# Moving the fourth GRU step of the last ten node blocks between the edge levels of a two-layer graph network

## The edit

The last ten blocks (39 to 48; `KEPT` = 39) stop after their third step in the dense part. Their fourth step, the residual and the norm are done later as 20 units of 512 nodes: four in front of each of the edge levels 0, 1 and 2, and eight in front of level 3. A unit loads its rows of `tx[3]` and `tx[0]`, turns the former, copies them to a state buffer with VectorE, does a GRU step without edges on the half banks that the edge groups use, turns the result back, adds, norms and stores. The dense turns with three steps have an order of their own. The edge gathers have 16 buffers in place of 4, and the scatters of the last level stand behind all of its gathers in GpSimd's queue.

```diff
+    IDLE = (4, 4, 4, 8)
+    NU = sum(IDLE)
+    KEPT = D - NU // 2
...
+    STEP = {}
+    for d in range(D + 1):
+        for s in range(4):
+            if d < D if s % 2 == 0 else 1 <= d <= (D if s == 1 else KEPT):
+                STEP[d, s] = len(STEP)
+    DENSE = len(STEP)
...
+    ORDER = []
+    for l in range(LEVELS):
+        ORDER += [(None, u) for u in range(sum(IDLE[:l]), sum(IDLE[:l + 1]))]
+        ORDER += [(l, g) for g in range(NG)]
...
-        xsE = [b[:, s * JE:(s + 1) * JE, :] for b in (xs, xd) for s in range(2)]
+        xsE = [b[:, s * JE:(s + 1) * JE, :] for b in (xs, xd, zD, mTr, xTr, xdd, hTr0, hTr1) for s in range(2)]
+        RING = len(xsE)
+        x3U = [b[:, s * JE:(s + 1) * JE, :] for b in xr for s in range(2)]
+        hU = [x1T[:, s * GS:(s + 1) * GS] for s in range(2)]
+        vU = [b[:, s * JE:(s + 1) * JE, :] for b in [z1, xn, xf] + vO + stg[1:] for s in range(2)]
...
# sync engine, behind its dense loop
+            for u in range(4):
+                load_unit(u)
+            for q, (l, g) in enumerate(ORDER):
+                for u in range(4, NU):
+                    if AT[None, u] == q + 4 or q == 0 and AT[None, u] < 4:
+                        load_unit(u)
...
# GpSimd, edge levels
                 for g in range(NG):
-                    q = l * NG + g
-                    if q >= 4:
-                        pool.wait_ge(me_filled, q - 3)
-                    gather(xsE[q % 4], tx[l][:, :], idxX, g * JE, blocks_e(g), g_edge[q % 4])
-                    if l == LEVELS - 1 and g >= 11:
-                        scatter(g - 11)
-            for g in range(NG - 11, NG):
+                    n = l * NG + g
+                    if n >= RING:
+                        m = n - RING
+                        pool.wait_ge(me_filled, AT[m // NG, m % NG] + 1)
...
+                    gather(xsE[n % RING], tx[l][:, :], idxX, g * JE, blocks_e(g), g_edge[n % RING])
+            for g in range(NG):
                 scatter(g)
...
# TensorE, dense turns without a fourth step
+            for d in range(KEPT + 1, D + 2):
+                even, odd = d < D, d <= D
+                h, h2 = hT[d % 2], hT[(d - 1) % 2]
+                if even:
+                    pe.wait_ge(x1_ready, d + 1)
+                    reset(d, 0, x1T)
...
+                if odd:
+                    reset(d, 1, h2)
...
+                if odd:
+                    new(d, 1, h2)
+                    update(d, 1, h2)
...
+                if even:
+                    reset(d, 2, h)
+                    new(d, 2, h)
...
# TensorE, edge levels
+            rows_in(0)
+            rows_in(1)
+            for q, (l, g) in enumerate(ORDER):
+                a, w, h = q % 2, width(q), state(q)
...
+                if m is None:
+                    nc.tensor.matmul(U[0][:, bank], whT[:, 0:P], h, start=True, stop=True).then_inc(r_filled, 1)
+                else:
+                    nc.tensor.matmul(U[0][:, bank], whT[:, 0:P], h, start=True, stop=False)
+                    nc.tensor.matmul(U[0][:, bank], wlT[:, l, 0:P], m, start=False, stop=True).then_inc(r_filled, 1)
...
+                if q:
+                    rows_of(q - 1)
+                if q + 2 < len(ORDER):
+                    rows_in(q + 2)
+            rows_of(len(ORDER) - 1)
...
# VectorE, edge levels
+                if l is None:
+                    before = [p for p in range(q % 2, q, 2) if ORDER[p][0] is None]
+                    if before:
+                        dve.wait_ge(te_filled, before[-1] + 1)
+                    else:
+                        dve.wait_ge(h_ready, DENSE)
+                    V.tensor_copy(hU[a], MG[:, a * 512:a * 512 + w]).then_inc(scan_ready, 1)
+                    return
```

More of the change, by code:

```diff
@@ L226, in gcn_resnorm_ggnn_resnorm @@
         eps_G, rstd_G, nmr_G = sem("eps_ready_G"), sem("rstd_ready_G"), sem("nmr_ready_G")
[L228 to L233, removed]
+        BE = []
+        for l, sizes in ((None, [4, 4, 4, 4, 4]), (LEVELS - 1, [4, 4, 4, 4, 4, 3, 2])):
+            first = 0
+            for n in sizes:
+                BE.append([AT[l, k] for k in range(first, first + n)])
+                first += n
+        BLOCKS = 4 * JE
+        assert sum(BE, []) == LAST
+        NORMED = {}
+        for batch in BE:
+            for q in batch:
+                NORMED[max([batch[-1] + 3] + [p + 1 for p in NORMED])] = q
+        stE_ = sb("stE", [P, BLOCKS, 6])
+        agE = sb("agE", [P, BLOCKS, 2])
+        sdE = sb("sdE", [P, BLOCKS])
+        rsE = [sb(f"rsE{i}", [P, BLOCKS]) for i in range(2)]
+        nmE = [sb(f"nmE{i}", [P, BLOCKS]) for i in range(2)]
         def bank(name):
@@ L291, in gcn_resnorm_ggnn_resnorm @@
         st_out = [sem(f"st_out{i}") for i in range(3)]
-        g_xs = [sem("g_xs0"), sem("g_xs1")]
+        g_xs = [sem(f"g_xs{i}") for i in range(3)]
         g_xd = [sem("g_xd0"), sem("g_xd1")]
@@ L322, in gcn_resnorm_ggnn_resnorm @@
         hE_ready = sem("hE_ready")
-        g_edge = [sem(f"g_edge{i}") for i in range(4)]
+        g_edge = [sem(f"g_edge{i}") for i in range(RING)]
+        ld_unit = [sem(f"ld_unit{i}") for i in range(4)]
+        st_unit = [sem(f"st_unit{i}") for i in range(4)]
         me_filled = sem("me_filled")
@@ L366, in stage, with staged_by, first_gathered, edge_gathered @@
             return 1 + 3 * (d - 1) + (1, 0, 2)[k - 1]
+        def staged_by(n):
+            return 16 * (n // 2 + 1)
         STAGED = 3 * D
[L370 to L376, removed]
+        def first_gathered(i, sides=2):
+            return 16 * sum(blocks_c(p) for p in range(i % sides, i + 1, sides))
+        def edge_gathered(n):
+            return 16 * sum(blocks_e(p % NG) for p in range(n % RING, n + 1, RING))
         @block.sync
@@ new lines, in store_unit @@
+            def store_unit(q):
+                u = ORDER[q][1]
+                sp.wait_ge(oE_ready, PLACE[q] + 1)
+                if u >= 4:
+                    sp.wait_ge(st_unit[u % 4], 16 * (u // 4))
+                sp.dma_start(unit_rows(out, u), vU[u % len(vU)][:, :, :]).then_inc(st_unit[u % 4], 16)
+            for u in range(4):
[4 more added lines that the diff above has]
+                        load_unit(u)
+                if l == LEVELS - 1:
+                    for a in ((0, 1) if g == 0 else (g + 1,) if g + 1 < NG else ()):
+                        if a >= 2:
+                            sp.wait_ge(vE_ready, PLACE[AT[l, a - 2]] + 1)
+                        else:
+                            sp.wait_ge(g_ready, NC)
+                            sp.wait_ge(st_xn0, 16 * NC)
+                        sp.dma_start(xnE[a % 2][:, 0:blocks_e(a), :],
+                                     edge_rows(tx[0], N, a * JE, blocks_e(a))).then_inc(ld_xnE[a % 2], 16)
+                if q and ORDER[q - 1][0] in range(LEVELS - 1):
+                    m, p = ORDER[q - 1]
+                    n = m * NG + p
+                    sp.wait_ge(ee_ready, n + 1)
+                    sp.dma_start(edge_rows(tx[m + 1], N, p * JE, blocks_e(p)),
+                                 stE[n % 2][:, 0:blocks_e(p), :]).then_inc(st_edge[n % 2], 16)
+                if ORDER[NORMED.get(q - 1, -1)][0] is None:
+                    store_unit(NORMED[q - 1])
@@ L507, in _ @@
             for a in range(3):
-                sp.wait_ge(st_out[a], 16 * ((D + 2 - a) // 3))
+                sp.wait_ge(st_out[a], 16 * ((KEPT + 2 - a) // 3))
+            for a in range(4):
+                sp.wait_ge(st_unit[a], 16 * ((NU + 3 - a) // 4))
             sp.wait_ge(s_scat, 16 * NT)
@@ L755, in first_turned @@
                     pe.wait_ge(zD_left, i)
-                turn(MG, xsA[i % 2], blocks_c(i), m_filled)
+                turn(MG, xsA[i % 3], blocks_c(i), m_filled)
             def first_by(i):
@@ L890, in _ @@
                     pe.wait_ge(h_ready, done(d - 1, 2))
+                fourth = (d, 3) in STEP
+                if fourth:
                     new(d, 3, h)
@@ L898, in _ @@
                     turn(MU, xn, JD, x1_filled)
-                if 1 <= d <= D:
+                if fourth:
                     reset(d, 3, h)
@@ L903, in _ @@
                     first_layer(zmm_filled)
+                if fourth:
+                    update(d, 3, h)
                 if 1 <= d <= D:
-                    update(d, 3, h)
                     if d + 2 < D:
@@ L914, in _ @@
                     back(MU, h, JD, t_filled[2])
-            def sums(q):
-                g, a = q % NG, q % 2
-                pe.wait_ge(g_edge[q % 4], edge_gathered(q))
+            for d in range(KEPT + 1, D + 2):
[4 more added lines that the diff above has]
+                    reset(d, 0, x1T)
+                if d + 1 < D:
+                    pe.wait_ge(sig_ready, d + 2)
+                    pe.wait_ge(e_ready[2], d - 1)
+                    back(MU, xT, JD, sb_filled)
+                if even:
+                    new(d, 0, x1T)
+                if d < KEPT + 2:
+                    pe.wait_ge(h_ready, done(d - 2, 3))
```

(198 more changed lines are left out.)

420 lines of the change are left out of this document (206 added, 214 removed).

## The computation

```python
# x: 50000 x 128, src and dst: 12500 edges, dst sorted
def gcn(x):                       # first layer: two graph convolutions with self loops, then a sigmoid
    h = gcn_conv(x, W1, b1, src, dst, n)
    return sigmoid(gcn_conv(h, W2, b2, src, dst, n))

def ggnn(x):                      # second layer: four GRU steps with the same weights
    x0 = x
    for l in range(4):
        m = x @ weight[l]
        agg = segment_sum(m[src], dst, n)
        x = gru_cell(agg, x, w_ih, w_hh, b_ih, b_hh)
    return x + x0

x = layernorm(x + gcn(x))
x = layernorm(x + ggnn(x))        # x + ggnn(x) is 2 * x0 + the state after four steps
```

## The kernel as it stood

| | before |
|---|---|
| median of the timed runs (lowest to highest) | 2473.07 us (2472.92 to 2473.8) |
| the profiled execution's own time, and its span | 2476.55 us, 2474.7 us |
| busy, share of the span | PE 89%, DVE 80%, ACT 66%, POOL 57% |
| busy in the 50 us from 1550 (dense part) | PE 49.48, DVE 48.71, ACT 44.48, POOL 11.58 us |
| busy in the 50 us from 1950 (edge level) | PE 50.00, DVE 38.47, ACT 21.00, POOL 38.43 us |
| busy in the 100 us from 1650 (end of the dense part, first edge groups) | PE 68.72, DVE 55.97, ACT 48.26 us |
| busy in the 50 us from 2350 (last edge level) | PE 35.22, DVE 29.95, ACT 19.71, POOL 38.72 us |

### Profiler output for the unedited kernel

The page is one execution under the profiler, slowest core; times in us unless marked ns, Lnnn a source line. Parts: engine busy times, 40 slices in busy tenths (PEclk is TensorE's granted clock), DMA queues, the critical chain, the costliest instruction groups (busy, mean ns, idle before and its releaser), DMA issues.

```text
span 2474.7 us, 28072 instructions
## 1 busy us (share of the span) xinstructions
PE 2203.5 (89%) x8198; PEld 1196.1 (48%) x8198; DVE 1968.6 (80%) x3862; ACT 1644.9 (66%) x2495; POOL 1414.9 (57%) x1253
## 2 busy tenths in 40 slices
PE   4888999988999999999999999995997998979770
PEld 3444555545555555555555555542554554544330
DVE  3567689877899999999999999984775775759761
ACT  2567777867877888888888888874443443434442
POOL 2788788877871444444444443213764737737776
PEclk8899999999999999999999999997998998989985
DMA  4223445444453444444444444332332322323221
GB/s 121 77 86 126 139 154 178 155 147 140 156 177 131 159 145 154 153 153 153 154 154 153 154 154 150 133 118 83 89 85 62 96 68 79 92 68 83 73 72 43
DMA packets 213226, 301.08 MB, mean 122 GB/s; under 512 B 28644, under 2 KB 156378, under 8 KB 212818
## 3 DMA queue, kind: packets, MB, share of 16 engines
q1 hardware_dynamic: 181714, 248.91, 30.4%
q0 software_dynamic: 31360, 50.38, 7.8%
HBM read 120.10 MB, written 180.36 MB: 121 GB/s over the span
## 4 chain that ended last, share of the span: by engine, by line
PE 47%; POOL 6%; DVE 5%; ACT 4%; issue 4%; DMA 1%; POOLq 0%; DVEq 0%; ACTq 0%
PE pU L699 20%; PE pM L681 4%; POOL out_dram L645 3%; PE pU L945 3%; PE pU L946 3%; PE pU L953 3%; PE pU L961 3%; PE pU L960 3%; PE pM L958 3%; PE pM L693 2%; PE pG L675 2%; PE pM L675 2%; PE pU L681 1%; POOL xd L515 1%; POOL xs L515 1%
## 5 line engine op out<-in xcount | busy, mean ns | idle before, releaser
L699 PE MATMUL pU<-hT,whT 128*128 128x512 f32 x1764 | 841.0, 611 | 79.7 <-ACT zS L973 56.7
L699 PEld LDWEIGHTS pU<-hT,whT 128*128 128x128 f32 x1764 | 319.1, 194 | 417.7 <-issue 348.1
L973 ACT ACTIVATE rS<-pU,brz 128x1024 f32<-128x1024 f32 (+2 forms) x296 | 286.3, 967 | 276.6 <-PE pU L946 205.6
L521 POOL TENSOR_SCALAR rsP<-agP 128x16 f32<-128x16 f32 (+1 forms) x53 | 49.9, 942 | 508.1 <-DVE agP L1277 487.9
L973 ACT ACTIVATE zS<-pU,brz 128x1024 f32<-128x1024 f32 (+2 forms) x296 | 284.2, 960 | 46.4 <-PE pU L699 29.2
L1295 DVE SCALAR_TENSOR_TENSOR rS<-pU,b,rS 128x1024 f32<-128x1024 f32 x196 | 249.7, 1274 | 59.7 <-ACT rS L973 37.2
L515 POOL DMA_INDIRECT xd<-tx,idxX x196 | 198.7, 1014 | 129.0 <-DMA tx<-stg 69.9
L699 PE MATMUL pU<-x1T,whT 128*128 128x512 f32 x588 | 270.9, 593 | 0.0
L986 ACT ACTIVATE rS<-rS,b 128x1024 f32<-128x1024 f32 x196 | 224.5, 1146 | 53.9 <-DVE rS L1295 52.9
L1304 DVE TENSOR_TENSOR dS<-hT,rS 128x1024 f32<-128x1024 f32 x147 | 179.1, 1219 | 93.4 <-ACT rS L986 93.1
L515 POOL DMA_INDIRECT xs<-tx,idxX x196 | 198.6, 1013 | 95.3 <-issue 58.2
(11 more groups left out here) (189 smaller groups left out, 4039.3 us busy)
## 6 DMA issues: line engine op xcount, KB each, us to landing
tx<-stg SPq DMA_DIRECT2D x147, 512.0 KB, 2.8
xr<-in_x_dram SPq DMA_DIRECT2D x49, 512.0 KB, 3.7
tx<-xn SPq DMA_DIRECT2D x49, 512.0 KB, 2.8
xf<-tx SPq DMA_DIRECT2D x49, 512.0 KB, 4.4
out_dram<-vO SPq DMA_DIRECT2D x49, 512.0 KB, 5.3
tx<-stg SPq DMA_DIRECT2D x72, 256.0 KB, 2.3
xd_d<-hE SPq DMA_DIRECT2D x12, 512.0 KB, 5.3
tz<-zs SPq DMA_DIRECT2D x12, 512.0 KB, 3.2
```

The costliest lines, as they stand in the source:

```text
L699: ins = nc.tensor.matmul(to[:, b * 512:(b + 1) * 512], whT[:, c * P:(c + 1) * P], h[:, b * 512:(b + 1) * 512], start=True, stop=True)
L973: return nc.scalar.activation(to, of, ACT.Sigmoid, bias=bias)
```

## Measured

Faster: a run takes 1.2% less time than it did.

| | before | after |
|---|---|---|
| median of the timed runs (lowest to highest) | 2473.44 us (2472.92 to 2475.26) | 2443.27 us (2441.28 to 2444.38) |
| ratio, 95% interval | | 0.9883 (0.987 to 0.9895) |
| span of the profiled execution | 2474.7 us | 2440.5 us |

The kernel is 1.2% faster. First the head of the page of the kernel after: VectorE and ScalarE now work more in all, TensorE a little less, and the span is 34 us shorter.

What follows compares the result with a forecast made beforehand. TensorE was taken to bound the dense part and GpSimd's queue the last level. The terms -63 + 9 + 12 - 5 = -47 us gave 2426 us, set at 2423 for norms falling into VectorE's slack; range 2400 to 2448 us.

Steps and rivals of the forecast that it cites:

- TensorE sets the dense turns, so a step less saves 6.0 us of each: Dense part: TensorE, busy 49.48 of 50 us, keeps setting the pace; a fourth step costs it 6.0 us, ten 60 us.
- The order with three steps loses some: Dense part: the order with three steps gives up some of the saving; no size of its own was given.
- The last two steps ran alone and give back some more: End of the dense part: the last two steps had nothing to overlap, so removing them saves some more; no separate size.
- the dense part's term: Dense part in all: 63 us off an end at about 1708.9 us.
- Level 0 "+9 us": Level 0: four units need 22 to 24 us where 17 are free, and their loads start late; about 9 us more.
- Levels 1 and 2 "+12 us": Levels 1 and 2: four units need 22 to 24 us where 17 are free; about 6 us more at each.
- Eight units in front of level 3 are free: Level 3: eight units add nothing, since GpSimd's queue of 98 gathers and 98 scatters sets the 268 us.
- -5 us for the waits between scatters and gathers: Level 3: GpSimd's work stays the same, its waits between scatters and gathers go; 5 us off.
- The strongest rival: Three-step dense turns, chain-bound, save nothing and units add in full behind VectorE; about 2490 us; slower given 0.05.

## Looking back

### Why the prediction was right, and where its sum was off

The kernel went from 2473.44 to 2443.27 us, 30 us faster; forecast were 2423 us, 2400 to 2448, and a gain of 50. The direction and the range held, the sum behind them did not: its largest term, the full dense turns, gave less than half of what was forecast, and a part of the change that the forecast did not price made up for some of it. The main cause of the gain is that the dense part ends 60 us earlier (1648.9 us in the trace, before 1708.9), because ten blocks do a step less there in an order that fits three steps, and because a buffer more relieves GpSimd's queue ahead of them; 26 us of it are given back where the moved units are done. In the traces: -60.0 + 14.6 + 4.8 + 6.1 + 0.3 = -34.2 us, and the spans differ by 34.2. The timed runs differ by 30: the profiled execution of the kernel before was 3.1 us above its median, that of the kernel after 1.0 us below.

1. **"TensorE sets the dense turns, so a step less saves 6.0 us of each": wrong, and the weakest step.** Eight of the ten steps were taken out of full turns, 48 us at this price. These eight turns took 243.8 us before and 223.4 after, 20.4 us less: the first became 2.1 us longer, the other seven 3.2 us shorter each, 27.3 in place of 30.6. In those seven TensorE's work did fall by 5.6 us a turn, from 30.1 to 24.5. But it then stood still for 2.8 us of each, nearly all of it waiting for ScalarE: 9.1 us in seven turns for the sigmoid of the first layer, 6.4 for the update gate's, 2.7 and 0.8 for two copies. ScalarE was busy for only 21.8 us of such a turn, so TensorE waited for the moment of its results and not for a full engine. The forecast also held that VectorE and ScalarE lose more work than TensorE: VectorE lost 7.5 us a turn, ScalarE 5.1. With another 1.7 us of TensorE's work taken out of each turn it became only 0.7 us shorter. An engine at 99% says what sets the turn now; it doesn't say what sets it when the work is gone.

2. **"The order with three steps loses some": right in sign, and it decides the case.** With the old order kept and only the fourth step left out of it, the turns took 31.0 us, no less than the 30.6 us with four steps, and the kernel took 2472.77 us, level with the kernel before (0.9997, 0.9988 to 1.0007). The fourth step's gates had filled TensorE's time around the turn of the normed rows, ScalarE's copy, the first layer and its sigmoid; without them these waits lay bare, 1 to 2 us each, once per turn. They are half of the 3.6 us by which such a turn is longer than with the order of its own. The other half is the clock: the granted clock was 0.92 there in place of 0.99, so a part of the time it stood at the lower level of 1.2 GHz, and the same work kept TensorE busy for 26.3 us per turn in place of 24.5. "TensorE: Matmul & The Clock Gate" of the Trainium skill (Part 1, What's actually happening) says that the throttled state is the default and that activity releases it; the traces agree, as the turns with the larger gaps had the lower clock.

3. **"The last two steps ran alone and give back some more": right, and undersized.** From the last full turn to the end of the dense part it took 67.4 us before and 40.2 after, 27.2 us less, more than the eight turns together, where two steps at 6.0 us would be 12. There the steps of the last blocks follow each other with nothing beside them, and the last fourth step cost its whole chain through three engines: TensorE's waits there fell by 8.4 us, from 16.9 to 8.5, and its busy time by 18.8 us.

4. **The third buffer was not seen at all.** Far ahead of the ten blocks the change also gives the first graph convolution three buffers for its gathered rows in place of two. The kernel after is 12.4 us ahead in the trace before the first three-step turn. GpSimd's queue had waited three times, 13.0 us in all, for TensorE to turn such a buffer. A third buffer put into the kernel before, with nothing else, took 8 us off (0.9969, 0.9957 to 0.9982). It is about a quarter of the gain, and it hid the miss of point 1: the dense part's term came out at -60 where -63 was forecast, from other parts than those of the forecast. That is luck, and so is the range: without these 8 us the kernel would have taken some 2451 us (an estimate, 2443.27 and 8), above its upper end of 2448.

5. **Level 0 "+9 us": measured +14.6.** The forecast gave level 0 the same 17 us of idle TensorE for the units to fill as the other levels, and 3 us more for loads that start late. Before the change there was such idle time, 13.3 us, since in GpSimd's queue the first gather stood behind the norm of the last dense rows (1715.64 us, the dense part ended at 1708.9). But the change itself closes it: with no fourth step at the end of the dense part that norm is gone, and the first gather starts at 1636.33 us, ahead of the dense part's end at 1648.9. With the four units moved from here to level 3 the stretch from the dense part's end to the first gather of level 1 took 159.5 us; it took 186.5 with them and 171.9 before the change. So they cost 27 us. A wait of 8.2 us for the first unit's rows is part of the 27, as their load is queued behind the last dense stores: with the loads issued one turn earlier TensorE began 1.4 us after the dense part, and the stretch took 179.5 us, 7.0 less.

6. **Levels 1 and 2 "+12 us": measured +10.9, by another sum.** The forecast took the idle time of TensorE between two levels for 17 us and a unit for 5.5 to 6 us of VectorE. In these 17 us TensorE was idle for 12.0 only, since the gates of a last, half group stand in them; and a unit is cheaper: where units follow each other TensorE begins one every 4.4 us. From the last gate of a level's last group to the first gate of the next level's second group it took 23.8 us before and takes 26.7 us with four units in between, 2.8 us more. 2.4 of them lie ahead of the next level's first gather, which comes 8.3 us behind the last gate in place of 5.9; the last group's turn back, for one, now stands behind a unit's gates, 4.1 us behind the last gate in place of 2.5. Then two groups that carry the units' norm take 6.9 us each in place of 6.0, 1.8 us in all. Together this is nearly the 4.8 us by which the stretch to level 2 grew; why the next one grew by 1.3 us more stays open. In the first of the two groups TensorE waits 0.8 us for VectorE, which does the norm's statistics first, and 0.5 us for ScalarE: the norm needs the square root, and ScalarE loads a function table for it and another for the way back, 1.28 us each. "ScalarE: Activation LUTs" of the Trainium skill (What ACT_TABLE_LOAD costs) gives 1.283 us and 1.38 us more of draining for each; the trace agrees on the first, but the root begins 0.01 us behind the load's end, and the load 0.02 us behind the instruction ahead of it, so no such drain is seen.

7. **"Eight units in front of level 3 are free": right. "-5 us for the waits between scatters and gathers": wrong, +0.3.** From its first gather to the end the last level takes 265.7 us, before 265.4. Before, GpSimd's queue had waited for others for only 1.2 us in all of it, so there was nothing to gain; between any two of its transfers it stands idle for 0.3 us in both traces. The 16 buffers let the queue run on while the units are done: with four buffers the level took 301.6 us and the kernel 2478.36 us. What moving the scatters behind the gathers does by itself was not run. The slack ends soon after eight units: with twelve the level took 275.4 us, since scatters waited 13.9 us for normed rows. Still, the four units of level 0 are better off there: with 0, 4, 4, 12 units the kernel took 2425.69 us.

The strongest rival was three-step turns bound by the chain of one block's steps, which save nothing, with 2490 us. With the old order this is what the turns did (31.0 us against 30.6), though the kernel then took 2472.77 us, as the start and the end of the dense part were still shorter. The change holds against the rival because of the order of its own.

### What to carry to other kernels

Work taken from the busiest engine shortens a stage only as far as nothing else was hidden behind that work: ahead of the forecast, list what the removed instructions were covering (here ScalarE's normed rows, a copy and a sigmoid), and put something else there. Before idle time is counted as room, ask whether the change itself closes it, as at level 0. Work moved into idle time is free where a queue or another engine sets the stage, and only to the size of the slack; look at the queue's own waits first, and give the hole with the most slack the most. In a long diff, cost every changed buffer count by its row in the waits, even far from the part that the title names.

### What was not expected of the hardware

With nearly a fifth of TensorE's work taken out and no other order, the turn didn't become shorter at all (31.0 us against 30.6), in part since the clock was lower as well: the granted clock was 0.92 in these turns, against 0.99 in the same turns with the order of their own and 1.00 with four steps.
